# Sixteen-head attention: keys masked in place of queries, scores as 32-row products in four banks, values query-major, and a new order of the two sequences

## The chip, the cores and the metric

The kernel is one launch on the 8 cores of one Trainium2 chip. The batch of 16 sequences is split two to a core; no core talks to another, and all run the same program on their own data. The metric is the device time in microseconds (us) of the slowest core.

## What is computed

The reference is a decoder stack of four layers on `x` of shape (16, 128, 128): 16 sequences of 128 tokens with 128 features. Each layer adds an attention block, a second (mostly cross-) attention block and a feed-forward block to the residual. Five of these blocks are the same at heart: softmax attention with 16 heads of 8 features each. They differ in where queries and keys come from:

- `L0_attn`: a window of 32 on either side, queries = keys = values = the normalised input, no projections
- `L0_xattn`: 77 context tokens as keys, with a mask added to the scores
- `L1_attn`: projected queries, keys and values with rotary positions
- `L1_xattn`: 77 context tokens, no mask
- `L2_attn`: for each head only the 25 queries with the largest spread of scores over 35 sampled keys get attention; the others get the mean of the values

```python
x = x + _L0_attn_ref(_layernorm(x), ...)          # window, then its own feed-forward part
x = x + _L0_xattn_ref(_layernorm(x), ctx, ctx, mask, ...)
x = x + _L0_ffn_ref(_layernorm(x), ...)           # 8 experts, top 1
x = x + _L1_attn_ref(_layernorm(x), ...)          # rotary
x = x + _L1_xattn_ref(_layernorm(x), ctx, ctx, ...)
x = x + _L1_ffn_ref(_layernorm(x), ...)           # quantised, low rank added
x = x + _L2_attn_ref(_layernorm(x), ...)          # top 25 queries per head
x = x + _L2_xattn_ref(...); x = x + _L2_ffn_ref(...)
x = x + _L3_attn_ref(...); x = x + _L3_xattn_ref(...); x = x + _L3_ffn_ref(...)
```

The other blocks have code of their own, which the change leaves as it is but for the order.

## The kernel before

Each core holds its two sequences as two **streams**, 0 and 1. A stream owns four of the eight PSUM banks and a set of SBUF tiles (`xn`, `qT`, `masked`, `p`, `pT`, ...). For every block and every engine there is a generator that issues instructions and yields between pieces; waits are on counting semaphores of the stream. `weave` joins the two streams of one engine: the table `TURNS` says, engine by engine, how many pieces of stream 0 come next, then how many of stream 1, and so on. So the order on each engine is fixed by numbers written in the file, and an instruction that waits holds back everything behind it, of both streams. `HUMS` are strings of 0 and 1 that say at which places TensorE runs a product of zeros whose result nobody reads (`hum_pe`, L409).

In a 16-head block the heads are taken in four **quarters** of four heads. Features of head h lie on partitions 8h to 8h+7 of `qT` and `kT`, so the four heads of a quarter fill 32 partitions. The steps of one quarter t are:

1. Score (`score_pe`, L457): one fp32 product over all 128 partitions. `qz[:, t]` is the query tile with all partitions but the quarter's 32 set to zero; `kTx[:, j]` is the key tile with only the rows of every fourth head kept. The 4 x 128 (or 4 x 77) columns are the quarter's four heads. Quarters use banks 0 and 1 in turn, so quarter t waits until quarter t-2 has been subtracted. The window block adds a second product in bf16 with the window's mask (L459).
2. VectorE takes the maximum (L534) and subtracts it (L538); ScalarE takes the exponential in place (L522).
3. Turn (`turn_pe`, L468): four transposes of `p` into bank 2; ScalarE copies them to `pT` (L516).
4. Value (`value_pe`, L477): four products with 32 columns of `vx` as weights (8 features and a column of ones, and what follows), one to each group of 32 output partitions of bank 3.
5. ScalarE copies the result, transposed as it is, to `ovT` (L512).
6. Back (`back_pe`, L484): a product with the constant `pack` turns it to query-major, 36 columns to a quarter.

After quarter 3 VectorE divides by the sum (L705, L715), TensorE transposes (L581), ScalarE adds the bias (L648), TensorE applies the output weights (L585) and VectorE adds to `x` (L427).

The masked tiles are made by `keys_act` (cross blocks: four ScalarE instructions, L597, with a bias table `kb4` set up on GpSimd), by `keys_dve` (the others: four VectorE instructions, L604), and by `queries_dve` (all blocks: four VectorE instructions, L609). In `L1_attn` the two rotary sums (L660) are on VectorE. In `L2_attn` the sampled keys are masked by four VectorE instructions (L1214), and their scores are already taken as four 32-row products, one to a bank (L1179).

An fp32 product shows as two records, each with its load of weights; a transpose shows as one.

## Time and profile before

| | us |
|---|---|
| median of 3 runs | 342.19 |
| lowest, highest | 341.81, 342.24 |
| the profiled execution, span of its slowest core (1) | 340.5 |
| spans of the eight cores in it | 333.3 to 340.5 |
| TensorE busy | 293.5 (86%) |
| VectorE busy | 206.8 (61%) |
| ScalarE busy | 155.1 (46%) |
| GpSimd busy | 34.5 (10%) |

Times come from the page of core 1 and from questions to its trace. A busy TensorE is one whose records cover the time, also with latency, and also at half its clock; the granted clock stands as a share of 2.4 GHz (1.00) in the views by stretch, 0.50 being 1.2 GHz. No engine is busy throughout, so what bounds the kernel is read from the chain of work that ended last, and in a stage from who waits there. The five 16-head blocks with their joins take about 17 to 40, 49 to 68, 123 to 161, 154 to 182 and 206 to 246 us of the span; streams overlap in them, and where two blocks overlap the stretches do.

### The profile page before, as it was taken

Reading aid. Unit: us, or ns where it says so; the run is one execution under the profiler, and the core shown is the slowest. Engines: PE = TensorE matmul, PEld = TensorE weight load, DVE = VectorE, ACT = ScalarE, POOL = GpSimd, SP = SyncE. Lnnn points to the kernel's source line nnn. Section 1 sums busy time; section 2 is a strip of 40 time slices with the busy share of each in tenths; the row PEclk is TensorE's granted clock in tenths of the full one; section 3 lists DMA queues with packets and bytes.
Section 4 is the critical chain, followed back from the end, with each engine's and each line's share of the span. In section 5 each row is a group of like instructions: output and inputs, shape, how many; then the busy total and the mean of one; then the engine's idle time right before and its main releaser. Section 6 shows DMA issues by size and latency. Waiting matters only on the chain.

```text
span 340.5 us, 5471 instructions; the slowest of 8 cores (333.3 to 340.5 us)
## 1 busy us (share of the span) xinstructions
PE 293.5 (86%) x1925; PEld 206.7 (61%) x1925; DVE 206.8 (61%) x713; ACT 155.1 (46%) x447; POOL 34.5 (10%) x71
## 2 busy tenths in 40 slices
PE   8279878889999987998998987798899888978985
PEld 3036555569989983555663454446667674748874
DVE  2367569645776548865543348996368233547986
ACT  1036556633776850474753112744366543233331
POOL 1120140030000000000001111001024110000000
PEclk9859999956999998997895559996999975597998
DMA  6499980000000006300000000000000000000000
GB/s 147 157 329 333 312 309 7 2 0 0 2 2 2 2 0 231 142 1 0 2 2 1 0 0 1 2 0 2 0 2 2 2 0 0 0 2 0 3 0 15
DMA packets 4352, 17.14 MB, mean 50 GB/s; under 512 B 1123, under 2 KB 2019, under 8 KB 3558
## 3 DMA queue, kind: packets, MB, share of 16 engines
q1 hardware_dynamic: 4326, 16.81, 14.8%
q8 instruction: 15, 0.25, 0.3%
q14 instruction: 11, 0.09, 0.1%
HBM read 16.68 MB, written 0.13 MB: 49 GB/s over the span
## 4 chain that ended last, share of the span: by engine, by line
PE 60%; DVE 20%; ACT 9%; issue 4%; DMA 3%; POOL 2%; SPq 1%; DVEq 0%; ACTq 0%
PE ps L457 8%; PE ps L468 6%; PE ps L877 5%; PE ps L878 5%; PE ps L849 5%; PE ps L409 3%; DMA idx_i<-in_idx 3%; PE ps L477 3%; PE ps L414 3%; PE ps L1072 2%; DVE acc L1030 2%; PE ps L423 1%; DVE p L538 1%; DVE val L986 1%; PE ps L1286 1%
## 5 line engine op out<-in xcount | busy, mean ns | idle before, releaser
L392 POOL TENSOR_TENSOR rstd<-ve,neghalf 128x1 f32<-128x1 f32 x36 | 19.9, 552 | 253.5 <-DVE ve L388 253.5
L457 PE MATMUL ps<-masked 128*128 128x512 f32 (+1 forms) x80 | 40.1, 598 | 4.1 <-DVE masked L609 4.1
L877 PE MATMUL ps<-xnT,w_all 128*128 128x128 f32 x192 | 41.3, 299 | 1.3 <-DVE hT L989 1.3
L878 PE MATMUL ps<-xnT,w_all 128*128 128x128 f32 x192 | 40.0, 293 | 0.0
L849 PE MATMUL ps<-w_all,hT 128*128 128x128 f32 x192 | 33.4, 286 | 4.5 <-DVE acc L1030 4.3
L877 PEld LDWEIGHTS ps<-xnT,w_all 128*128 128x128 f32 x192 | 31.6, 207 | 3.0 <-DVE hT L989 1.8
L917 ACT ACTIVATE sg<-ps,gate_half 128x128 f32<-128x128 f32 x64 | 24.2, 378 | 18.2 <-PE ps L878 17.9
L878 PEld LDWEIGHTS ps<-xnT,w_all 128*128 128x128 f32 x192 | 31.9, 208 | 0.0
L534 DVE TENSOR_REDUCE smx<-ps 128x4 f32<-128x512 f32 (+1 forms) x40 | 24.0, 601 | 12.1 <-PE ps L457 6.5
L516 ACT COPY pT<-ps 128x512 f32<-128x512 f32 (+1 forms) x40 | 23.3, 584 | 17.5 <-PE ps L468 17.3
L468 PE MATMUL ps<-consts,p 128*128 128x128 f32 (+1 forms) x160 | 26.8, 295 | 5.1 <-ACT p L522 4.8
L849 PEld LDWEIGHTS ps<-w_all,hT 128*128 128x128 f32 x192 | 27.1, 196 | 6.7 <-DVE acc L1030 6.6
L409 PE MATMUL ps<-zeros_bf 128*128 128x512 bf16 x57 | 27.8, 514 | 1.7 <-DVE wt L1055 1.2
L468 PEld LDWEIGHTS ps<-consts,p 128*128 128x128 f32 (+1 forms) x160 | 18.7, 151 | 13.5 <-ACT p L522 10.2
L983 DVE SCALAR_TENSOR_TENSOR hT<-sg,val 128x128 f32<-128x128 f32 x64 | 17.4, 289 | 14.3 <-ACT val L918 13.7
L538 DVE TENSOR_TENSOR p<-ps,smx 128x512 f32<-128x512 f32 (+1 forms) x40 | 24.1, 604 | 1.1
L918 ACT ACTIVATE val<-ps,cols 128x128 f32<-128x128 f32 x64 | 24.2, 378 | 0.0
L418 ACT COPY xnT<-ps 128x128 f32<-128x128 f32 x26 | 6.8, 266 | 38.0 <-PE ps L414 37.9
L522 ACT ACTIVATE p<-p 128x512 f32<-128x512 f32 (+1 forms) x40 | 22.1, 561 | 4.2 <-DVE p L538 4.1
L414 PE MATMUL ps<-consts,xn 128*128 128x128 f32 x26 | 9.5, 375 | 11.8 <-DVE xn L396 11.7
L457 PEld LDWEIGHTS ps<-masked 128*128 128x128 f32 x80 | 13.7, 203 | 8.6 <-issue 3.7
L477 PE MATMUL ps<-pT,vx 128*32 128x128 f32 (+1 forms) x320 | 16.9, 289 | 1.9 <-ACT pT L516 1.9
(285 smaller groups left out, 501.4 us busy)
## 6 DMA issues: line engine op xcount, KB each, us to landing
w_all<-in_w SPq DMA_DIRECT2D x4, 1536.0 KB, 17.9
w_all<-in_w SPq DMA_DIRECT2D x1, 3076.0 KB, 11.8
w_all<-in_w SPq DMA_DIRECT2D x1, 2048.0 KB, 32.7
w_all<-in_w SPq DMA_DIRECT2D x5, 256.0 KB, 23.8
w_all<-in_w SPq DMA_DIRECT2D x1, 768.0 KB, 28.7
w_all<-in_w SPq DMA_DIRECT2D x1, 512.0 KB, 5.8
w_all<-in_w SPq DMA_DIRECT2D x1, 400.0 KB, 27.4
wt<-in_qw SPq DMA_DIRECT2D x1, 384.0 KB, 21.9
```

The lines of the kernel that those rows point to most:

```text
L409: nc.tensor.matmul(z.bank[bank], zeros_bf[:, 0:128], zeros_bf[:, :], start=True, stop=True)
L457: ins = nc.tensor.matmul(dst, z.qz[:, t, :], z.kTx[:, :, 0:c.nk], start=True, stop=not c.window)
L468: ins = nc.tensor.transpose(z.bank[2][0:c.nk, j * S:(j + 1) * S], z.p[:, t, j * c.nk:(j + 1) * c.nk], ident)
L477: ins = nc.tensor.matmul(z.bank[3][32 * j:32 * j + 32, 0:S], z.vx[0:c.nk, first:first + 32], z.pT[0:c.nk, t, j, :], start=True, stop=True)
L516: nc.scalar.copy(z.pT[0:c.nk, t - 1, :, :].rearrange("p j s -> p (j s)"), z.bank[2][0:c.nk, :]).then_inc(z.sem["pt_ready"], 1)
L534: nc.vector.tensor_reduce(z.smx[:, t, :], sv, AX.X, ALU.max).then_inc(z.sem["s_max"], 1)
L538: nc.vector.tensor_tensor(z.p[:, t, 0:4 * c.nk].rearrange("p (j k) -> p j k", j=4), sv, z.smx[:, t, :].unsqueeze(2).broadcast_to([128, 4, ...
L849: ins = nc.tensor.matmul(z.bank[3][:, 0:D], z.hT[:, e % 2, b, :], m.weights(i, "out"), start=(b == 0), stop=(b == m.nb - 1))
L877: nc.tensor.matmul(gate_ps, m.weights(j, "gate"), z.xnT, start=True, stop=True)
L878: nc.tensor.matmul(value_ps, m.weights(j, "value"), z.xnT, start=True, stop=True).then_inc(z.sem["f_psum"], 1)
L917: nc.scalar.activation(z.sg[:, j % 2, :], gate_ps, ACT.Tanh, scale=0.5, bias=gate_half[:, e * 8 + 4 + b:e * 8 + 5 + b])
L918: nc.scalar.activation(z.val[:, j % 2, :], value_ps, ACT.Identity, bias=col("L0f_b1", e * 8 + b)).then_inc(z.sem["sg_ready"], 1)
```

## The change

It rewrites the 16-head blocks and the order table:

- **Scores.** `score_pe` issues all four quarters at once, as products over 32 partitions each (`queries(z)[rs, :]` against `kTx[rs, :, :]`), quarter t into bank t, and signals once. The zero-filled query tiles and their 40 VectorE instructions are gone.
- **Masked keys.** `keys_dve` makes `kTx` with one VectorE instruction on 4 x nk columns, the key bias included where there is one. In cross blocks this moves the work from ScalarE (16 instructions) to VectorE, ahead of `xn`. `kb4` is gone.
- **Window.** The mask is put in the bank ahead of the scores for quarters 0 to 2 and behind for quarter 3. The keys are read from bank 3, from a second transpose of `xn`.
- **Turn.** Quarter t is transposed into its own bank t.
- **Values.** `pT` of a head is the weight and 9 columns of `vx` move over it, so the result is query-major at once, in bank 0. The copies `ovT` and the `pack` products are gone (40 each). The number of value products stays at 160, with full 128-column weights.
- **Rotary sums** go to GpSimd (`rope_pool`), and all four rotary products on VectorE come before the masked keys.
- **`L2_attn`.** Projections of keys and values are issued ahead of the sampled scores; sampled keys are masked by one instruction; the mean and the selection use bank 1.
- **Output bias** is issued ahead of the wait for the divided result, in bank 3.
- **Order.** `TURNS` is new on all engines for the whole program, and `HUMS` has 49 ones where it had 57.

```diff
-        def score_pe(pe, c, at, z, t):
-            if t == 0:
-                pe.wait_ge(*at("k_ready", 4))
-            pe.wait_ge(*at("qz_ready", t + 1))
-            if t >= 2:
-                pe.wait_ge(*at("s_sub", t - 1))
...
-            dst = z.bank[t % 2][:, 0:4 * c.nk]
-            ins = nc.tensor.matmul(dst, z.qz[:, t, :], z.kTx[:, :, 0:c.nk], start=True, stop=not c.window)
...
+        def score_pe(pe, c, at, z):
+            for t in range(QUARTERS):
+                rs = slice(32 * t, 32 * t + 32)
+                first = not c.window or t == 3
+                ins = nc.tensor.matmul(z.bank[t][:, 0:4 * c.nk], c.queries(z)[rs, :], z.kTx[rs, :, 0:c.nk],
+                                       start=first, stop=not c.window or t < 3)
             ins.then_inc(z.sem["s_psum"], 1)
...
         def turn_pe(pe, c, at, z, t):
             pe.wait_ge(*at("p_ready", t + 1))
-            if t >= 1:
-                pe.wait_ge(*at("pt_ready", t))
             for j in range(HQ):
-                ins = nc.tensor.transpose(z.bank[2][0:c.nk, j * S:(j + 1) * S], z.p[:, t, j * c.nk:(j + 1) * c.nk], ident)
+                ins = nc.tensor.transpose(z.bank[t][0:c.nk, j * S:(j + 1) * S], z.p[:, t, j * c.nk:(j + 1) * c.nk], ident)
...
                 first = (HQ * t + j) * VW
-                ins = nc.tensor.matmul(z.bank[3][32 * j:32 * j + 32, 0:S], z.vx[0:c.nk, first:first + 32],
-                                       z.pT[0:c.nk, t, j, :], start=True, stop=True)
-            ins.then_inc(z.sem["o_psum"], 1)
-
-        def back_pe(pe, c, at, z, t):
-            pe.wait_ge(*at("ov_ready", t + 1))
-            nc.tensor.matmul(z.bank[3][:, S + t * OW:S + (t + 1) * OW], z.ovT[:, t, :], const("pack"),
-                             start=True, stop=True).then_inc(z.sem["ob_psum"], 1)
+                ins = nc.tensor.matmul(z.bank[0][:, first:first + VW], z.pT[0:c.nk, t, j, :],
+                                       z.vx[0:c.nk, first:first + VW], start=True, stop=True)
+            if t == QUARTERS - 1:
+                ins.then_inc(z.sem["o_psum"], 1)
...
-        def keys_dve(c, z, src):
-            for j in range(HQ):
-                nc.vector.tensor_scalar(z.kTx[:, j, :], src, heads4[:, j:j + 1], None, ALU.mult).then_inc(z.sem["k_ready"], 1)
-
-        def queries_dve(z, src):
-            for t in range(QUARTERS):
-                nc.vector.tensor_scalar(z.qz[:, t, :], src, const("quarters")[:, t:t + 1], None,
-                                        ALU.mult).then_inc(z.sem["qz_ready"], 1)
+        def keys_dve(dve, c, at, z, src, sem):
+            own = (heads4s if c.mask else heads4).unsqueeze(2).broadcast_to([128, HQ, c.nk])
+            dve.wait_ge(*at(sem, 1))
+            if c.window or c.kind == "rope":
+                nc.vector.tensor_tensor(z.kTx[:, :, 0:c.nk], src.unsqueeze(1).broadcast_to([128, HQ, c.nk]), own,
+                                        ALU.mult).then_inc(z.sem["k_ready"], 1)
+            else:
+                nc.vector.scalar_tensor_tensor(out=z.kTx[:, :, 0:c.nk], in0=src.unsqueeze(1).broadcast_to([128, HQ, c.nk]),
+                                               scalar=col(c.pre + "_bk"), in1=own, op0=ALU.add,
+                                               op1=ALU.mult).then_inc(z.sem["k_ready"], 1)
...
+        def rope_pool(pool, at, z):
+            pool.wait_ge(*at("rope", 2))
+            nc.gpsimd.tensor_tensor(z.kT, z.rope[:, 0, :], z.rope[:, 1, :], ALU.add).then_inc(z.sem["kT_ready"], 1)
+            yield
+            pool.wait_ge(*at("rope", 4))
+            nc.gpsimd.tensor_tensor(z.qT, z.rope[:, 2, :], z.rope[:, 3, :], ALU.add).then_inc(z.sem["q_ready"], 1)
+            yield
...
-HUMS = ['01111111110011111111010000010011010111111000',
-        '11000100011101111111011101100111100101111011']
+HUMS = ['100000111100101111101000000010111011101111',
+        '111011101011111100111000000001010110111111']
```

Two places of the new order. First, TensorE in `L1_attn`, from the first scores of stream 1 on; the digit behind a name is the stream, L457 and L459 are scores, L468 and L472 turns, L477 and L480 values, L484 the `pack` product. Before:

```order
L457 MATMUL ps<-masked1 128x512 x2
L414 MATMUL ps<-consts,xn0 128x128
L409 MATMUL ps<-zeros_bf 128x512
L566 MATMUL ps<-xnT0,w_all 128x128 x2
L569 MATMUL ps<-xnT0,w_all 128x128 x2
L571 MATMUL ps<-w_all,xnT0 128x128
L468 MATMUL ps<-consts,p1 128x128 x4
L457 MATMUL ps<-masked1 128x512
L477 MATMUL ps<-pT1,vx1 32x128 x4
L468 MATMUL ps<-consts,p1 128x128 x4
L484 MATMUL ps<-consts,ovT1 128x36
L457 MATMUL ps<-masked1 128x512
```

After:

```order
L459 MATMUL ps<-masked1,qT1 128x512 x4
L419 MATMUL ps<-consts,xn0 128x128
L561 MATMUL ps<-xnT0,w_all 128x128 x2
L564 MATMUL ps<-xnT0,w_all 128x128 x2
L566 MATMUL ps<-w_all,xnT0 128x128
L472 MATMUL ps<-consts,p1 128x128 x8
L480 MATMUL ps<-vx1,pT1 128x9 x4
L472 MATMUL ps<-consts,p1 128x128 x4
L459 MATMUL ps<-masked0,qT0 128x512 x4
L480 MATMUL ps<-vx1,pT1 128x9 x4
```

The stream's scores stand together ahead of everything of its softmax, and a quarter is left with a turn and a value.

Second, VectorE in `L0_attn`, from the normalisation of stream 0 to the second subtraction. Before:

```order
L396 TENSOR_SCALAR xn0<-x,mv0,rstd0 128x128
L604 TENSOR_SCALAR masked0<-xnT0,consts 128x128 x4
L609 TENSOR_SCALAR masked0<-xnT0,consts 128x128 x4
L396 TENSOR_SCALAR xn1<-x,mv1,rstd1 128x128
L534 TENSOR_REDUCE smx0<-ps 128x4
L538 TENSOR_TENSOR p0<-ps,smx0 128x512
L604 TENSOR_SCALAR masked1<-xnT1,consts 128x128 x4
L609 TENSOR_SCALAR masked1<-xnT1,consts 128x128 x4
L534 TENSOR_REDUCE smx0<-ps 128x4
L538 TENSOR_TENSOR p0<-ps,smx0 128x512
```

After:

```order
L401 TENSOR_SCALAR xn0<-x,mv0,rstd0 128x128
L401 TENSOR_SCALAR xn1<-x,mv1,rstd1 128x128
L607 TENSOR_TENSOR masked0<-ps,consts 128x512
L607 TENSOR_TENSOR masked1<-ps,consts 128x512
L520 TENSOR_REDUCE smx0<-ps 128x4
L523 TENSOR_TENSOR p0<-ps,smx0 128x512
L520 TENSOR_REDUCE smx0<-ps 128x4
L523 TENSOR_TENSOR p0<-ps,smx0 128x512
```

The masked keys of stream 0 now stand behind `xn1`, where they stood ahead of it, and sixteen instructions have become two.

## Rows read from the trace of the kernel before

**Rows 1.** The page's head, and busy time by engine
```profile
span 340.5 us, 5471 instructions; the slowest of 8 cores (333.3 to 340.5 us)
PE 293.5 (86%) x1925; PEld 206.7 (61%) x1925; DVE 206.8 (61%) x713; ACT 155.1 (46%) x447; POOL 34.5 (10%) x71
```
**Rows 2.** The page's chain that ended last: shares by engine, then by line
```profile
PE 60%; DVE 20%; ACT 9%; issue 4%; DMA 3%; POOL 2%; SPq 1%; DVEq 0%; ACTq 0%
PE ps L457 8%; PE ps L468 6%; PE ps L877 5%; PE ps L878 5%; PE ps L849 5%; PE ps L409 3%; DMA idx_i<-in_idx 3%; PE ps L477 3%; PE ps L414 3%; PE ps L1072 2%; DVE acc L1030 2%; PE ps L423 1%; DVE p L538 1%; DVE val L986 1%; PE ps L1286 1%
```
**Rows 3.** Stretches of the five blocks: us, busy by engine, clock, DMA share, GB/s
```profile
17.00:40.00 23.00, 20.21 (x136) 11.19 (x136) 14.62 (x32) 11.75 (x28) 2.49 (x6) 0.84 0.97 324
49.00:68.00 19.00, 16.13 (x141) 10.93 (x141) 15.15 (x44) 12.27 (x34) 1.06 (x2) 1.00 0.07 25
123.00:161.00 38.00, 32.18 (x212) 20.20 (x211) 26.58 (x79) 16.73 (x44) 1.74 (x3) 0.91 0.22 84
154.00:182.00 28.00, 24.55 (x170) 15.54 (x169) 14.27 (x46) 16.48 (x45) 1.72 (x4) 0.81 0.01 1
206.00:246.00 40.00, 33.80 (x224) 21.14 (x221) 29.64 (x102) 18.96 (x42) 1.64 (x3) 0.91 0.00 1
```
**Rows 4.** Groups by line and shape, TensorE: count, busy us, mean ns, idle before
```profile
L457 PE MATMUL ps<-masked 128*128 128x512 f32 x48 | 28.2, 679 | 3.3 <-DVE masked L609 3.3
L468 PE MATMUL ps<-consts,p 128*128 128x128 f32 x96 | 16.2, 296 | 4.3 <-ACT p L522 4.0
L484 PE MATMUL ps<-consts,ovT 128*128 128x36 f32 x80 | 12.9, 253 | 0.4 <-ACT ovT L512 0.4
```
**Rows 5.** Groups by line and shape, VectorE
```profile
L538 DVE TENSOR_TENSOR p<-ps,smx 128x512 f32<-128x512 f32 x24 | 16.6, 690 | 0.8
L534 DVE TENSOR_REDUCE smx<-ps 128x4 f32<-128x512 f32 x24 | 16.4, 684 | 8.1 <-PE ps L459 5.1 <-PE ps L457 2.8
L609 DVE TENSOR_SCALAR masked<-qT,consts 128x128 f32<-128x128 f32 x32 | 7.0, 280 | 3.3 <-ACT qT L635 3.2
L1214 DVE TENSOR_SCALAR f<-ps,cols,consts 128x35 f32<-128x35 f32 x8 | 1.9, 299 | 1.6 <-PE ps L1168 1.6
```
**Rows 6.** Order in time, weight loads in `L0_xattn` at full clock: start, us
```profile
57.04 0.30 PEld L457 LDWEIGHTS ps<-masked 128*128 128x128 f32 x2
57.76 0.16 PEld L477 LDWEIGHTS ps<-pT,vx 77*32 77x32 f32 x8 [0.42 <-ACT pT L516]
58.12 0.87 PEld L468 LDWEIGHTS ps<-consts,p 128*77 128x77 f32 x8 [0.20 <-ACT p L522]
58.95 0.30 PEld L484 LDWEIGHTS ps<-consts,ovT 128*128 128x128 f32 x2
...
63.62 0.52 PEld L484 LDWEIGHTS ps<-consts,ovT 128*128 128x128 f32 x4
```
**Rows 7.** Order in time, TensorE in `L2_attn`: four 32-row products
```profile
215.91 0.52 PE L1179 MATMUL ps<-f,qT 32*128 32x140 f32 x8
```
**Rows 8.** Order in time, VectorE in `L0_attn`
```profile
18.23 0.47 DVE L396 TENSOR_SCALAR xn<-x,mv,rstd 128x128 f32<-128x128 f32 x1 [5.67 <-POOL rstd L392]
...
35.85 0.69 DVE L538 TENSOR_TENSOR p<-ps,smx 128x512 f32<-128x512 f32 x1
...
38.83 0.34 DVE L396 TENSOR_SCALAR xm<-on,mv,rstd 128x128 f32<-128x128 f32 x1 [0.66 <-POOL rstd L392]
40.05 0.26 DVE L705 RECIPROCAL rec<-ps 128x16 f32<-128x16 f32 x1 [0.88 <-PE ps L484]
```
**Rows 9.** Order in time, VectorE: end of `L1_attn` for its second stream
```profile
160.35 0.29 DVE L427 TENSOR_TENSOR x<-x,ps 128x128 f32<-128x128 f32 x1 [0.75 <-PE ps L585]
```
**Rows 10.** A stretch at the start of `L0_ffn`
```profile
69.00:72.00 3.00, 2.83 (x10) 2.29 (x11) 1.19 (x7) 0.63 (x2) 1.80 (x1) 0.50 0.00 0
```
**Rows 11.** Instructions of L512: ns min/median/max, first and last start
```profile
L512 ACT COPY ovT<-ps x40: 247/266/271, 25.1 to 240.7; 128x128 f32<-128x128 f32 x40
```
**Rows 12.** Order in time, GpSimd: a sum of two 128x128 tiles
```profile
194.73 0.45 POOL L1139 TENSOR_TENSOR xs<-x,xn 128x128 f32<-128x128 f32 x1
```

248 lines of the change are left out of this document (117 added, 131 removed), and 44 rows, old and new, of the table TURNS.

## The prediction

> **What bounds the kernel now.** I read the head of the page first: TensorE is covered 86% of the span, VectorE 61%, ScalarE 46% [rows 1]. That would make TensorE the bound if cover were work, but its records hold latency and half-clock time. So the chain that ended last comes second: TensorE has 60% of it, VectorE 20%, ScalarE 9%; by line the score products (L457) have 8%, which is 27 us, the turns (L468) 6%, the value products (L477) 3% [rows 2]. These are lines of the five 16-head blocks; the experts' products (L877, L878, L849) have 5% each and are not touched. Third I read the stretches of the five blocks, in sum 148 us with some overlap [rows 3]: in none is an engine busy all the time, TensorE is at 16 to 34 us of 19 to 40, VectorE at 15 of 19 in `L0_xattn` and 30 of 40 in `L2_attn`, and 27 of 38 in `L1_attn`. So most blocks run on a chain that passes between the engines, `L0_xattn` is near both TensorE and VectorE, and the front part of `L2_attn` goes at VectorE's pace. What else the reader should see is who ends VectorE's idle time ahead of the maximum: in 7.9 of 8.1 us it is a score product or its window mask [rows 5]. A change that gives VectorE its scores early pays there.
>
> **The change part by part.** Five blocks with two streams of four quarters make 40 quarters.
>
> *Scores.* Before, a 512-column product takes 28.2 / 24 = 1.18 us, with the half-clock stretches in it [rows 4]; scaled by the clock of 0.84 to 0.91 in these stretches [rows 3] that is 1.05 us at full clock (my estimate). A 308-column one takes 57.76 - 57.04 = 0.72 us from its load to the next [rows 6]. After, a stream has one set of four. No row of before shows 32-row products of 512 columns, but one shows 32-row products of 140 columns, four to four banks: eight records in 0.52 us [rows 7]. One after another they would take no less than 4 x 140/512 x 1.05 = 1.15 us, so they run side by side. I take a set at the price of one product, 1.05 or 0.72 us; the bounds are that and four products. Removed per block: six products, 6.3 us or 4.3 us of TensorE.
>
> *Values.* Before, a quarter's value takes 58.12 - 57.76 = 0.36 us, since four groups of output columns run side by side [rows 6], and the `pack` product 0.22 (two records at the 0.11 us spacing below). After, it is four fp32 products with full 128-column weights and 9 columns to move, and the load sets the pace. The nearest rows are the four loads of two `pack` products, 0.52 us in all with 0.19 for the last, thus one load in 0.11 us [rows 6]; eight make 0.88 us. The 36 columns of those rows are four times the 9 here, so this may be high; the bounds are 0.58 (no change) and 1.76 (half clock). Added: 0.88 - 0.58 = 0.30 us a quarter, 2.4 us a block. A turn stays at 0.42 us.
>
> So TensorE falls by 6.3 - 2.4 = 3.9 us in a block of 128 keys and by 4.3 - 2.4 = 1.9 us in one of 77. In the chain the `ovT` copy (0.27 us [rows 11]) and the `pack` product leave, and the longer value takes their place: a quarter's tail is about even, and ScalarE is 40 x 0.27 = 10.7 us freer, which costs nothing and gives nothing where it was idle anyway.
>
> *Masks.* 40 query masks at 0.28 us [rows 5] leave VectorE, 11.2 us; 24 key masks leave it too, 6.7 us. Ten wide ones come: a 512-column instruction with two inputs takes 0.69 us (the subtraction is the nearest row [rows 5]), a 308-column one 308/512 of that and a little, 0.48. In `L0_xattn` and `L1_xattn` the wide one is new work for VectorE and stands ahead of `xn`, so it delays the transposition by up to 0.48 us a stream; the query masks that it pays for stood behind it, 1.12 us.
>
> *Rotary sums.* Two of 0.28 us a stream leave VectorE, two of 0.45 [rows 12] come on GpSimd, which is idle there; the queries' sum runs beside the key mask. Nothing on the path, or +0.2.
>
> Now the blocks, against the profiled 340.5 us.
>
> `L0_attn`: -2.6. Stream 1's `xn` still comes at 18.2, behind a DMA that the change leaves, and the masked keys of stream 0 now stand behind it. From there: 18.7, mask 0.7, a set at half clock 1.7, so VectorE starts its maxima at 21.1. It then needs 8 x (0.68 + 0.69) = 11.0 us [rows 5] and 0.6 for stream 0's division between, and ends at 32.7, where the last subtraction of before ended at 36.5 [rows 8]: -3.8. Its tail to L705 (36.5 to 40.05) stays. But the last turn of stream 1 now stands behind the transposition of stream 0's `xm`, and the feed-forward of stream 0 behind stream 1's last values; I give back 1.2.
>
> `L0_xattn`: -1.9. TensorE and VectorE are both near full; VectorE loses 8 x 0.28 - 2 x 0.48 = 1.3 us, TensorE 1.9.
>
> `L1_attn`: -4.9. TensorE's 3.9, and 1.0 ahead of the first score, which waited for four key masks and a query mask (1.4 us) and now for one instruction (0.7) and no longer for a second rotary round between them. The bounds are 3.9 and 7.3; the latter if all of VectorE's lost 11 us of waiting but the 4 of the joins went.
>
> `L1_xattn`: -2.5. TensorE's 1.9, and 0.6 for the copy and `pack` hop in the last quarter, since here the chain is bare.
>
> `L2_attn`: -4.0. VectorE loses 16 x 0.28 = 4.5 us of masks for 2 x 0.69, and 8 x 0.30 = 2.4 us on samples [rows 5] for 2 of about 0.35: 4.8 in all. Of that the front part, where it sets the pace, has most; I take 4.0.
>
> *Clock and order.* The granted clock falls to 0.50 behind stretches with little on TensorE, and `L0_ffn` starts so [rows 10]. The blocks get sparser in products, and eight zero products are gone. I count one more stretch as long as that row, 3 us, in a part that TensorE bounds: +1.5. The new order of the seven other blocks is taken at nothing, between -7 (half of the some 14 us at 0.50 at the start of `L0_ffn` no longer lost, as both streams now reach it together) and +7 (as much lost anew).
>
> Sum: 2.6 + 1.9 + 4.9 + 2.5 + 4.0 = 15.9 off, 1.5 on: 340.5 - 14.4 = 326.1. The median of the runs stands 1.7 above that span, so I predict 327.8 us.
>
> TensorE's page of the Trainium skill ("TensorE: Matmul & The Clock Gate", Part 3, measured speedup) gives four K=32 products of 512 columns as 3.07 times as fast together, not four times. By it a set would be 4 x 1.05 / 3.07 = 1.37 us, an estimate from that page, and the ten sets at most 3 us longer in all: 331. Which of the two holds, the 512-column sets of after will show; none ran before.
>
> **The rivals.**
>
> *Slower: the clock stays low in the blocks.* What a quarter leaves on TensorE is transposes and loads with 9 columns behind them, and before had a full product there. If the clock is at 0.50 there, a turn and a value take 2 x (0.42 + 0.88) = 2.6 us, 21 us a block of eight quarters where 10.4 were needed, and TensorE becomes the bound: some 6 us more a block over my forecast, 30 in all, 358. It decides from about two and a half blocks on, where the 14 to 16 us are used up; three or four blocks give 346 to 352. For it: the clock was at 0.81 in `L1_xattn` and 0.84 in `L0_attn` even with the score products [rows 3]. Against it: 1.00 in `L0_xattn` with TensorE covered 16 of 19 us, and turns and loads keep it covered as well as before. The same page says (Part 4, PE-mode transpose) that transposes do not count as busy for the clock as products do; by that rule this rival would be likelier, and no run here shows turns alone.
>
> *Much faster.* If besides the blocks the start of `L0_ffn` is at full clock, 7 us more go, and if `L1_attn` reaches its bound 2.4 more: 318.
>
> *The row products do not run side by side.* A set would be 4.2 us or 2.9 us, all of it ahead of the stream's first maximum: 4.2 - 1.05 = 3.2 us for six sets, 2.2 for four, 28 in all, of which half beside the other stream's work: 342. Against it the row of 0.52 us.
>
> *The value products eat it.* Nothing but TensorE's chain counts, and +2.4 a block is on it while the freed score time was beside VectorE's work: five blocks give -2 or -3 in all: 338 to 341. For it: L457's share of the chain is 27 of the 40 us that it takes, not all.
>
> **How the numbers follow.** Forecast 327.8 with a range of its own of 320 to 336: 0.52. Much faster, 318: 0.13. Values eat it, 338 to 341.5: 0.12, all but 0.02 of it faster by over 0.2%. Row products one by one, 342: 0.03, a third to each side and to none. Clock low in the blocks, 346 to 358: 0.20, of which 0.01 ends within 0.2%. A measurement of this kernel tells 0.2% (0.7 us) from no change. So faster 0.77, same 0.03, slower 0.20. The range of 313 to 350 leaves out about 0.1 above and less than 0.05 below.
>
> **What would show it.** Steps right: the 512-column sets of L459 take about 1.1 us at full clock for eight records; the loads of L480 stand 0.11 us apart, about 0.9 us a quarter; VectorE's idle time ahead of the maximum drops from 8.1 us to under 3; the chain's share of scores falls under 3% and that of turns and values together rises; `L1_attn` ends for its second stream some 9 us earlier than 160.4 [rows 9], and half of the gain is there by then. Wrong: a granted clock under 0.8 in the blocks (the slower rival), sets of 3 us or more, or a gain that is there at 180 us and gone at the end, which the new order of the unchanged blocks would have taken.

## The result, and the profile after

| | median of the runs, us | profiled execution, us | its slowest core's span, us |
|---|---|---|---|
| before | 342.2 | 342.2 | 340.5 |
| after | 377.7 (373.9 to 380.3) | 373.9 | 372.1 |

The change makes the kernel slower: ratio 1.099, 95% interval 1.092 to 1.105. I had predicted 327.8, with a range of 313 to 350. The sign is wrong and the time lies outside the range. Here and below, ratios and their intervals compare only executions in which neither half of the chip ran slow, while times are medians over all executions, so the two can differ a little.

The page of the kernel after, its head, the granted clock and the chain that ended last:

```profile
span 372.1 us, 5111 instructions; the slowest of 8 cores (364.3 to 372.1 us)
...
PE 328.6 (88%) x1839; PEld 260.5 (70%) x1839; DVE 196.9 (53%) x649; ACT 139.4 (37%) x389; POOL 36.5 (10%) x72
...
PEclk9695865557999995655555556555769596579999
...
PE 68%; DVE 17%; ACT 5%; issue 4%; POOL 2%; DMA 2%; SPq 1%; POOLq 0%; DVEq 0%; ACTq 0%
```

Against [rows 1, 2], VectorE and ScalarE did less, as planned, and TensorE did more: 328.6 us for 293.5, though it has 86 records fewer. Its share of the chain went from 60% to 68%. The clock row says why its work takes longer: wherever a 16-head block behind `L0_attn` stands it reads 5 (1.2 GHz) or little more.

The costliest groups of the page that answer to [rows 4, 5]:

```profile
L480 PEld LDWEIGHTS ps<-vx,pT 128*128 128x128 f32 (+1 forms) x320 | 63.3, 295 | 3.6 <-issue 2.6
L480 PE MATMUL ps<-vx,pT 128*128 128x9 f32 (+1 forms) x320 | 61.1, 323 | 0.3 <-ACT pT L505 0.3
...
L472 PE MATMUL ps<-consts,p 128*128 128x128 f32 (+1 forms) x160 | 38.4, 391 | 0.6 <-ACT p L501 0.6
...
L505 ACT COPY pT<-ps 128x512 f32<-128x512 f32 (+1 forms) x40 | 23.2, 582 | 39.7 <-PE ps L472 39.5
...
L520 DVE TENSOR_REDUCE smx<-ps 128x4 f32<-128x512 f32 (+1 forms) x40 | 23.8, 598 | 8.9 <-PE ps L459 8.6
```

For the last one, the row of the kernel before with all 40 instructions ([rows 5] has the 24 of 128 keys alone):

```profile
L534 DVE TENSOR_REDUCE smx<-ps 128x4 f32<-128x512 f32 (+1 forms) x40 | 24.0, 601 | 12.1 <-PE ps L457 6.5 <-PE ps L459 5.1
```

and the row of the kernel after for those 24:

```profile
L520 DVE TENSOR_REDUCE smx<-ps 128x4 f32<-128x512 f32 x24 | 16.2, 680 | 6.8 <-PE ps L459 6.8
```

The value products (L480) are now the largest group of all. The turns (L472) are the same 160 records as before and are busy 38.4 us for 26.8. VectorE's wait ahead of the maximum shrank only from 12.1 to 8.9 us (from 8.1 to 6.8 for 128 keys), and ScalarE waits 39.5 us for turns.

Where the time went is seen by blocks. I cut both executions, on their slowest cores, at the moments at which the second stream has its `x`. Columns: the stretch, its length, busy time and records of TensorE, of its weight loads, VectorE, ScalarE, GpSimd, then the granted clock, DMA share and GB/s. The kernel before, `L0_xattn`, `L1_attn`, `L1_xattn`, `L2_attn`, `L2_xattn`:

```profile
49.60:74.40 24.80, 20.87 (x158) 14.47 (x158) 17.51 (x53) 14.14 (x39) 3.73 (x4) 0.89 0.03 11
...
128.60:160.60 32.00, 27.40 (x175) 15.95 (x176) 24.10 (x69) 14.47 (x36) 1.09 (x2) 0.90 0.26 99
160.60:182.10 21.50, 19.64 (x148) 12.67 (x146) 10.71 (x35) 13.61 (x35) 1.64 (x3) 0.82 0.01 2
...
207.90:245.70 37.80, 31.98 (x213) 20.24 (x213) 27.67 (x98) 18.50 (x41) 1.64 (x3) 0.91 0.00 1
245.70:274.20 28.50, 26.61 (x241) 19.95 (x238) 16.02 (x47) 15.77 (x34) 7.15 (x11) 1.00 0.01 2
```

The kernel after, the same five blocks:

```profile
46.80:77.40 30.60, 26.62 (x126) 23.15 (x122) 14.66 (x39) 8.91 (x21) 1.09 (x2) 0.55 0.05 17
...
133.80:166.80 33.00, 30.50 (x159) 25.22 (x157) 18.86 (x44) 11.06 (x23) 3.96 (x6) 0.63 0.25 96
166.80:196.80 30.00, 29.07 (x133) 24.66 (x132) 11.50 (x34) 11.27 (x24) 1.19 (x3) 0.50 0.00 1
...
222.20:269.30 47.10, 42.29 (x199) 32.65 (x197) 26.03 (x83) 15.87 (x31) 1.64 (x3) 0.58 0.00 1
269.30:307.00 37.70, 32.30 (x232) 24.82 (x232) 15.79 (x46) 14.16 (x33) 7.25 (x11) 0.77 0.00 1
```

The differences are 5.8, 1.0, 8.5, 9.3 and 9.2 us. With the four stretches not shown (`L0_attn` with its feed-forward -2.8, `L0_ffn` +2.2, `L1_ffn` -0.4, from `L2_ffn` on -1.1) they make 31.7 us, which is the whole difference of 369.7 and 338.0 us at the last `x`. Two things stand out: in the four attention blocks TensorE is covered as well as before or better while its clock is at 0.50 to 0.63, and `L2_xattn`, whose code is unchanged, loses 9.2 us.

The eight cores run the same instructions on their own data, so the other seven tell how far one core can be trusted. Each cut at its own moments, in the same two executions:

| lowest to highest of eight cores | before, us | clock | after, us | clock |
|---|---|---|---|---|
| `L0_attn` with its feed-forward | 45.4 to 49.6 | 0.86 to 0.96 | 46.3 to 51.6 | 0.77 to 0.83 |
| `L0_xattn` | 24.4 to 24.8 | 0.86 to 0.92 | 29.3 to 30.7 | 0.54 to 0.61 |
| `L1_attn` | 31.8 to 32.8 | 0.84 to 0.95 | 31.7 to 33.0 | 0.62 to 0.66 |
| `L1_xattn` | 19.1 to 21.5 | 0.82 to 1.00 | 25.5 to 30.1 | 0.50 to 0.63 |
| `L2_attn` | 37.4 to 40.6 | 0.78 to 0.91 | 41.8 to 50.3 | 0.54 to 0.67 |
| `L2_xattn` | 28.5 | 1.00 | 37.7 to 40.4 | 0.70 to 0.77 |

The losses in `L0_xattn`, `L1_xattn`, `L2_attn` and `L2_xattn` are there on every core. The 2.8 us gained in `L0_attn` are not: there the spread between cores is larger than the difference.

What a turn and a value take is read from TensorE's timeline of the kernel after, first at full clock (20 to 30 us, 0.98):

```profile
23.16 1.04 PE L480 MATMUL ps<-vx,pT 128*128 128x9 f32 x8
24.06 1.07 PE L472 MATMUL ps<-consts,p 128*128 128x128 f32 x8
24.97 1.03 PE L480 MATMUL ps<-vx,pT 128*128 128x9 f32 x8
```

and at 0.50:

```profile
60.34 1.71 PE L480 MATMUL ps<-vx,pT 77*128 77x9 f32 x8
61.90 1.11 PE L472 MATMUL ps<-consts,p 128*77 128x128 f32 x4
62.81 1.71 PE L480 MATMUL ps<-vx,pT 77*128 77x9 f32 x8
```

A quarter's values take 24.06 - 23.16 = 0.90 us at full clock and 61.90 - 60.34 = 1.56 us at half. A turn takes half of 24.97 - 24.06, 0.46 us, and 62.81 - 61.90 = 0.91 us. The two value rows differ in more than the clock: the first reads 128 rows, the second 77. The row for 77 rows at full clock (0.81 us to what follows) stands below, with the zero products. A set of four score products at 0.50 takes 237.47 - 235.44 = 2.03 us (in `L2_attn`):

```profile
235.44 2.09 PE L459 MATMUL ps<-masked,qT 32*128 32x512 f32 x8 [0.50 <-DVE cand L688]
237.47 1.97 PE L472 MATMUL ps<-consts,p 128*128 128x128 f32 x8
```

### The profile page after: what moved, and what is told of

Read it like the earlier page. It is cut to its first block, busy times and chain, and to the rows that moved or that the text cites. A ratio compares the mean times of both kernels' runs of the same rounds, so it can differ in the third digit from the quotient of the medians.

```text
span 372.1 us, 5111 instructions; the slowest of 8 cores (364.3 to 372.1 us)
## 1 busy us (share of the span) xinstructions
PE 328.6 (88%) x1839; PEld 260.5 (70%) x1839; DVE 196.9 (53%) x649; ACT 139.4 (37%) x389; POOL 36.5 (10%) x72
## 4 chain that ended last, share of the span: by engine, by line
PE 68%; DVE 17%; ACT 5%; issue 4%; POOL 2%; DMA 2%; SPq 1%; POOLq 0%; DVEq 0%; ACTq 0%
PE ps L480 14%; PE ps L472 8%; PE ps L871 4%; PE ps L872 3%; PE ps L843 3%; PE ps L459 3%; PE ps L414 3%; PE ps L1066 2%; PE ps L1270 2%; PE ps L419 2%; PE ps L1275 2%; DMA idx_i<-in_idx 2%; PE ps L1319 2%; DVE val L980 2%; DVE p L523 1%
## 5 line engine op out<-in xcount | busy, mean ns | idle before, releaser
L480 PEld LDWEIGHTS ps<-vx,pT 128*128 128x128 f32 (+1 forms) x320 | 63.3, 295 | 3.6 <-issue 2.6
L480 PE MATMUL ps<-vx,pT 128*128 128x9 f32 (+1 forms) x320 | 61.1, 323 | 0.3 <-ACT pT L505 0.3
L397 POOL TENSOR_TENSOR rstd<-ve,neghalf 128x1 f32<-128x1 f32 x36 | 19.8, 549 | 272.4 <-DVE ve L393 272.4
L871 PE MATMUL ps<-xnT,w_all 128*128 128x128 f32 x192 | 39.7, 290 | 1.8 <-DVE hT L983 1.4
L472 PE MATMUL ps<-consts,p 128*128 128x128 f32 (+1 forms) x160 | 38.4, 391 | 0.6 <-ACT p L501 0.6
L872 PE MATMUL ps<-xnT,w_all 128*128 128x128 f32 x192 | 38.6, 284 | 0.0
L505 ACT COPY pT<-ps 128x512 f32<-128x512 f32 (+1 forms) x40 | 23.2, 582 | 39.7 <-PE ps L472 39.5
L843 PE MATMUL ps<-w_all,hT 128*128 128x128 f32 x192 | 31.6, 282 | 4.4 <-DVE acc L1024 4.0
L472 PEld LDWEIGHTS ps<-consts,p 128*128 128x128 f32 (+1 forms) x160 | 29.7, 221 | 4.8 <-issue 2.5
L871 PEld LDWEIGHTS ps<-xnT,w_all 128*128 128x128 f32 x192 | 30.5, 200 | 3.3 <-DVE hT L983 2.1
L872 PEld LDWEIGHTS ps<-xnT,w_all 128*128 128x128 f32 x192 | 30.6, 201 | 0.0
L414 PE MATMUL ps<-zeros_bf 128*128 128x512 bf16 x49 | 25.4, 535 | 0.0
L698 DVE RECIPROCAL rec<-ps 128x16 f32<-128x16 f32 x10 | 2.6, 258 | 34.0 <-PE ps L480 34.0
L432 DVE TENSOR_TENSOR x<-x,ps 128x128 f32<-128x128 f32 x16 | 4.6, 287 | 23.9 <-PE ps L594 15.6
```

The lines of the kernel that those rows point to most:

```text
L414: nc.tensor.matmul(z.bank[bank], zeros_bf[:, 0:128], zeros_bf[:, :], start=True, stop=True)
L472: ins = nc.tensor.transpose(z.bank[t][0:c.nk, j * S:(j + 1) * S], z.p[:, t, j * c.nk:(j + 1) * c.nk], ident)
L480: ins = nc.tensor.matmul(z.bank[0][:, first:first + VW], z.pT[0:c.nk, t, j, :], z.vx[0:c.nk, first:first + VW], start=True, stop=True)
L505: nc.scalar.copy(z.pT[0:c.nk, t - 1, :, :].rearrange("p j s -> p (j s)"), z.bank[t - 1][0:c.nk, :]).then_inc(z.sem["pt_ready"], 1)
L843: ins = nc.tensor.matmul(z.bank[3][:, 0:D], z.hT[:, e % 2, b, :], m.weights(i, "out"), start=(b == 0), stop=(b == m.nb - 1))
L871: nc.tensor.matmul(gate_ps, m.weights(j, "gate"), z.xnT, start=True, stop=True)
```

## The experiments

Theories at the start: (1) the light value products take TensorE's clock away; (2) their weight loads cost by themselves; (3) the scores or the new order are to blame. All times are medians; before was 342.6 to 344.5 in the same rounds. Stretches are those of the slowest core of one execution unless the text says otherwise. I name the runs by what they change.

### Each part alone, on the kernel before

**Values query-major, nothing else.**

```diff
-                ins = nc.tensor.matmul(z.bank[3][32 * j:32 * j + 32, 0:S], z.vx[0:c.nk, first:first + 32],
-                                       z.pT[0:c.nk, t, j, :], start=True, stop=True)
+                ins = nc.tensor.matmul(z.bank[3][:, S + first:S + first + VW], z.pT[0:c.nk, t, j, :],
+                                       z.vx[0:c.nk, first:first + VW], start=True, stop=True)
...
-                    back_pe(pe, c, at, z, t - 2)
...
-                    nc.scalar.copy(z.ovT[:, t - 2, :], z.bank[3][:, 0:S]).then_inc(z.sem["ov_ready"], 1)
```

> The kernel before with one part of the change: the value products query-major (transposed probabilities as weights, 9 columns each), no ovT copy and no pack product; scores, masks and order as before. Theory 1 (the light value products take the clock away): the granted clock in L0_xattn and L1_xattn falls from 1.00 and 0.81 to 0.5 to 0.7, and the time is 352 to 368 us. Theory 2 (the four weight loads cost by themselves, the clock stays): value quarter 0.9 us at full clock for 0.6, clock in the blocks as before within 0.05, time 341 to 346. Theory 3 (scores or the new order are to blame): 338 to 343, the copy and the pack hop gone.

Measured 372.5 us, 28 more than before. The stretches of `L0_xattn`, `L1_attn`, `L1_xattn` and `L2_attn`:

```profile
53.50:82.30 28.80, 25.13 (x142) 20.61 (x142) 17.70 (x53) 12.07 (x31) 3.73 (x4) 0.80 0.01 1
138.40:173.20 34.80, 30.83 (x159) 21.28 (x160) 24.08 (x69) 12.46 (x28) 1.09 (x2) 0.85 0.23 91
173.20:199.50 26.30, 23.38 (x132) 18.36 (x130) 10.75 (x35) 11.57 (x27) 1.64 (x3) 0.76 0.01 1
225.90:274.80 48.90, 44.35 (x195) 31.75 (x197) 28.03 (x98) 16.61 (x33) 1.76 (x3) 0.69 0.00 1
```

The time is 4 us above the range of theory 1, but the clock fell only in part: by 0.05 to 0.09 in three blocks and by 0.22 in `L2_attn`, which alone lost 11.1 us. On three of the other cores `L2_attn` kept 0.91 and took 38.8 to 38.9 us. The price at full clock is 40 x (0.90 - 0.58) = 13 us of TensorE (0.58 is the old value and `pack` of [rows 6]); I put the rest down to the clock, which is argued from the stretches and not measured apart.

**32-row score products, one quarter at a time**, in their old places and banks, and the same with the keys masked by one wide VectorE instruction in the three blocks in which VectorE masks them.

```diff
-            pe.wait_ge(*at("qz_ready", t + 1))
...
-            ins = nc.tensor.matmul(dst, z.qz[:, t, :], z.kTx[:, :, 0:c.nk], start=True, stop=not c.window)
+            rs = slice(32 * t, 32 * t + 32)
+            q = z.xnT if c.window else z.qT
+            ins = nc.tensor.matmul(dst, q[rs, :], z.kTx[rs, :, 0:c.nk], start=True, stop=not c.window)
```

> The kernel before with another part alone: each quarter's score product has 32 rows of the queries and of the masked keys, one quarter at a time in its old place and bank; the four query masks leave VectorE. Values, pack and order as before. Theory 1: the products stream as many columns, so only if it is rows that hold the clock does it fall; by theory 1 as it stands (values) clock as before, time 334 to 341 with VectorE 11 us less busy. Theory 3 (fewer rows take the clock away): clock in the blocks down by 0.2 or more, time 350 to 365.

> The kernel before with the row products and, in the three blocks where VectorE masks the keys, one wide instruction for four. Values and order as before. If the gain that was forecast from VectorE's masks is there when the value products stay, 330 to 339; if VectorE's masks were off the path, 340 to 343; if the row products take the clock away, above 350.

Measured 396.6 us (ratio 1.155, 1.147 to 1.164) and 398.5 (1.159, 1.151 to 1.166): 52 and 54 us more than before, more than any theory had said. The second kernel's stretches of `L0_xattn`, `L1_attn` and `L1_xattn`, in which everything but the row count and VectorE's masks is as before:

```profile
65.10:97.90 32.80, 29.64 (x160) 20.10 (x158) 16.29 (x46) 14.30 (x39) 3.73 (x4) 0.54 0.00 1
152.60:195.70 43.10, 39.57 (x175) 22.39 (x176) 21.64 (x50) 14.58 (x36) 1.09 (x2) 0.58 0.18 74
195.70:226.70 31.00, 29.40 (x148) 17.99 (x146) 10.19 (x32) 13.83 (x35) 1.64 (x3) 0.50 0.01 1
```

and one of its products, which now takes 20.18 - 18.18 = 2.00 us:

```profile
18.18 2.07 PE L462 MATMUL ps<-masked,xnT 32*128 32x512 f32 x2
20.18 0.61 PE L464 MATMUL ps<-window_bf,ident_bf 128*128 128x512 bf16 x1
```

TensorE is covered 29.6 of 32.8 us and yet has the lower clock. As many products move as many columns; only the rows that they read went from 128 to 32, and in the 96 that went the queries had been zero. The Trainium skill ("TensorE: Matmul & The Clock Gate", Part 1) says that the clock follows how busy TensorE has been; by cover these stretches are as busy as before (0.90 of the time for 0.84), so the trace doesn't bear that out where busy means covered. Theory 3, for the scores, is the one that these two runs show. That the wide key mask brings nothing here is plain from the two medians. The eight cores agree: `L0_xattn` 32.3 to 32.8 us at 0.54 to 0.56, `L1_xattn` 30.9 us at 0.50 on each. `L0_attn` with its feed-forward, not shown, takes 59.2 to 66.2 us for 45.4 to 49.6, so a good part of the 52 us is in a block that after does not lose.

**Both parts, in the old order.**

> The kernel before with both parts, still in its own order of pieces and with its own zero products. If the new order and the four-bank sets are to blame, about the sum of the two runs alone and not over 345. If the two parts together do what after does, 365 to 385 and a clock near 0.5 in all five blocks.

Measured 430.9 us (ratio 1.252, 1.247 to 1.256), far above both ranges that I had given. The two parts alone add 28 and 52 us, together 86.5: they add up and a little more. So the 377.7 of after are already the result of something that gives back 53 us. The four-bank sets are the likely cause, by the estimate at the end of the part on why the prediction was wrong; no run has the sets in the old order, and the new order and the other parts of the change stand in the same 53 us.

**64 rows.** The product reads the half of the rows that holds its quarter; query masks as before.

```diff
+            rs = slice(64 * (t // 2), 64 * (t // 2) + 64)
-            ins = nc.tensor.matmul(dst, z.qz[:, t, :], z.kTx[:, :, 0:c.nk], start=True, stop=not c.window)
+            ins = nc.tensor.matmul(dst, z.qz[rs, t, :], z.kTx[rs, :, 0:c.nk], start=True, stop=not c.window)
```

> The kernel before with score products that read 64 of the 128 rows (the half that holds the quarter), everything else, the query masks and the order too, as before. The same columns, the same number of products. If the clock follows the rows in use, it stands between before (0.82 to 0.91 in the blocks) and the 32-row run (0.50 to 0.58), and the time between 343 and 397 us: 350 to 385. If only 32-row products are bad or the masks' removal was the cause of the 52 us, 341 to 346.

Measured 385.1 us (ratio 1.122, 1.113 to 1.131). The same three blocks:

```profile
65.80:99.80 34.00, 30.72 (x158) 20.91 (x158) 17.88 (x54) 14.15 (x39) 3.73 (x4) 0.55 0.00 1
153.70:187.20 33.50, 29.65 (x175) 17.15 (x176) 24.35 (x68) 14.46 (x36) 1.09 (x2) 0.87 0.24 95
187.20:219.30 32.10, 30.56 (x147) 18.59 (x145) 11.12 (x34) 13.82 (x35) 1.64 (x3) 0.50 0.01 1
```

Here nothing but the rows read differs from before, not one instruction of another engine, and 42 us are lost. All eight cores show it: `L0_xattn` 34.0 us at 0.55 to 0.56, `L1_attn` 33.5 to 33.6 at 0.87 to 0.88, `L1_xattn` 32.1 at 0.50. The time lies between 128 rows (343) and 32 rows (397), nearer to 32; by blocks it is rather one or the other, `L1_attn` nearly as before, `L0_xattn` and `L1_xattn` as with 32. Whether it is the number of rows that counts, or that a product uses a part of them at all between products that use all, these runs don't tell apart.

### One part undone, on the kernel after

**Values in column groups again** (transposed, copied by ScalarE, packed), scores as four-bank sets of 32-row products, order as after; timed twice, on two chips.

```diff
-                ins = nc.tensor.matmul(z.bank[0][:, first:first + VW], z.pT[0:c.nk, t, j, :],
-                                       z.vx[0:c.nk, first:first + VW], start=True, stop=True)
+                ins = nc.tensor.matmul(z.bank[t][32 * j:32 * j + 32, 2 * S:3 * S], z.vx[0:c.nk, first:first + 32],
+                                       z.pT[0:c.nk, t, j, :], start=True, stop=True)
...
+                        nc.scalar.copy(z.ovT[:, u, :], z.bank[u][:, 2 * S:3 * S]).then_inc(z.sem["ov_ready"], 1)
```

> The kernel after with the value products of before (32-column groups side by side, transposed, copied by ScalarE and packed); scores as 32-row sets. Theory A: the clock stays near 0.5 in the blocks, since the scores stay; only TensorE's time for values falls, from 1.56 to about 1.2 us a quarter at half clock with pack, and hops come back: 362 to 376 us. Theory B: the clock comes back and with it most of the forecast, 332 to 350 us.

> The same values in columns with the new order to the end (350.7 us in its first run). If the new order costs L2_xattn 7 us and no more, 342 to 348 us here, 7 us behind the other; if it costs nothing, both agree within 1 us. The clock ahead of L2_attn, where the two kernels are the same instructions in the same order, shows how far one execution's blocks scatter.

Measured 350.7 us (ratio 1.008, 1.004 to 1.013) and 349.3 (1.009, 1.003 to 1.014). 27 of the 35 us are gone by undoing the values alone: in after's own order and with its 32-row sets, the value products are the larger part of the loss. A four-product set at full clock, from `L1_attn` (24.8 us there, clock 0.99, against 32.0 before):

```profile
140.30 1.14 PE L460 MATMUL ps<-masked,qT 32*128 32x512 f32 x8 [0.83 <-POOL qT L674]
141.38 0.43 PE L481 MATMUL ps<-pT,vx 128*32 128x128 f32 x8
```

Four products in 141.38 - 140.30 = 1.08 us. The expectation A, that the clock would stay near 0.5, holds on the slowest core in `L0_xattn` (0.52) and `L1_xattn` (0.50) but not in `L1_attn` (0.99) and `L2_attn` (0.72). The other cores of the first execution correct that reading. `L1_xattn` on the slowest core:

```profile
154.70:181.40 26.70, 25.70 (x149) 16.03 (x148) 11.51 (x35) 13.24 (x32) 1.26 (x3) 0.50 0.00 1
```

on another, with five more like it:

```profile
153.80:174.10 20.30, 19.11 (x148) 11.92 (x148) 11.54 (x34) 12.34 (x32) 1.25 (x3) 0.75 0.00 1
```

and on the eighth:

```profile
150.50:167.80 17.30, 15.64 (x148) 9.97 (x148) 11.28 (x35) 11.98 (x32) 1.23 (x3) 0.96 0.01 1
```

`L0_xattn` takes 21.7 to 21.8 us at 0.81 on three cores and 26.7 to 27.4 at 0.51 to 0.59 on five, `L1_attn` 24.8 to 26.3 at 0.84 to 0.99, `L2_attn` 36.8 to 40.0 at 0.72 to 0.85. So with the old values the clock comes back for the most part, as expectation B said, and stays near a half in one block on some cores. Where four 32-row products run side by side, all rows are in use at once, which may be why sets harm less than single products; that is argued and not shown.

**Full rows in the sets**, with and without the old values. One wide VectorE instruction a stream makes the zero-filled queries.

```diff
-                ins = nc.tensor.matmul(z.bank[t][:, 0:4 * c.nk], c.queries(z)[rs, :], z.kTx[rs, :, 0:c.nk],
+                ins = nc.tensor.matmul(z.bank[t][:, 0:4 * c.nk], z.qz[:, t, :], z.kTx[:, :, 0:c.nk],
```

> The kernel after with zero-filled queries again (one wide VectorE instruction a stream in place of the four of before), so that the four score products of a set have all 128 rows, one after another in their four banks; everything else as after. Theory A (products with all rows in use hold the clock, 32-row ones do not): the clock in the blocks rises from 0.5 to over 0.8, the longer sets (4.2 us for 1.1) are more than paid, 345 to 362 us. Theory B (the 9-column value products and their loads keep it low whatever the scores are): clock at 0.5 to 0.6, the sets cost 6 to 8 us a stream at half clock, 385 to 420 us.

> The kernel after with both old forms put back into its own order of pieces: values in column groups, zero-filled queries and 128-row score products, the four of a set one after another in four banks. With values in columns, full rows should bring the clock to over 0.85 in the blocks if rows hold it; the sets cost 3.1 us more a stream and block at full clock, 10 x 3.1 = 31 us of which VectorE's wait hides a part: 350 to 372 us. If the clock stays under 0.7 with all rows in use, 380 to 400, and rows are not what decides.

Measured 417.4 us (ratio 1.216) and 393.0 (1.140), both slower than the same kernel with 32 rows. The first lies in the range of theory B, though its clock (0.61 to 0.70) is above what B said; the second lies in a range that I had tied to a clock under 0.7, and it was at 0.74 to 0.86. The clock does rise (table below), but VectorE now waits for a whole set of long products. Its row of the second kernel:

```profile
L534 DVE TENSOR_REDUCE smx<-ps 128x4 f32<-128x512 f32 (+1 forms) x40 | 23.9, 599 | 46.1 <-PE ps L462 45.9
```

45.9 us for 8.6 in after. The four-bank set and the rows belong together: a set pays only with 32 rows.

The eight combinations (time of all runs, then the granted clock on the slowest core of one execution in `L0_xattn`, `L1_attn`, `L1_xattn`, `L2_attn`):

| order and banks | rows of a score product | values | time, us | clock |
|---|---|---|---|---|
| before | 128 | columns | 342.2 | 0.89 0.90 0.82 0.91 |
| before | 128 | query-major | 372.5 | 0.80 0.85 0.76 0.69 |
| before | 32 | columns | 398.5 | 0.54 0.58 0.50 0.58 |
| before | 32 | query-major | 430.9 | 0.55 0.53 0.50 0.55 |
| after | 32 | query-major | 377.7 | 0.55 0.63 0.50 0.58 |
| after | 32 | columns | 350.7 | 0.52 0.99 0.50 0.72 |
| after | 128 | query-major | 417.4 | 0.64 0.70 0.61 0.68 |
| after | 128 | columns | 393.0 | 0.77 0.86 0.74 0.82 |

(The third row is the kernel with wide keys.) In each of the four pairs the column form of the values saves 24 to 32 us. In the first three pairs of 128 and 32 rows with the same order and values, 128 rows have the higher clock in every block. In the fourth, columns in after's order, the other cores blur the picture of the slowest: sets of 32 rows have 0.84 to 0.99 in `L1_attn`, 0.75 on most cores in `L1_xattn` and 0.72 to 0.85 in `L2_attn`, sets of 128 rows 0.86 to 0.91, 0.74 to 0.89 and 0.81 to 0.83. Only in `L0_xattn` are full rows clearly ahead (0.77 to 0.85, against 0.51 to 0.59 on five cores).

**Zero products in the blocks.** One or two bf16 products of zeros behind the values of quarters 1 to 3.

```diff
                     value_pe(pe, c, at, z, t - 1)
+                    if t >= 2:
+                        for _ in range(1):
+                            nc.tensor.matmul(z.bank[t - 1], zeros_bf[:, 0:128], zeros_bf[:, :], start=True, stop=True)
```

> The kernel after with one bf16 zero product of 128 rows and 512 columns behind the value products of quarters 1, 2 and 3 of each stream and block (30 in all, 0.21 us each at full clock, 0.43 at half). If it is too little work on all rows that keeps the clock low, it rises in part: 355 to 370 us. If the zeros do nothing for it, they cost 30 x 0.43 = 13 us: 383 to 390.

> The same with two such zero products at each of the 30 places, 60 in all. If zeros hold the clock, 340 to 362 us with a clock over 0.8 in the blocks; if not, 26 us more than after, 396 to 405.

Measured 375.8 and 380.6 us, 2 us less and 3 us more than after's 377.7 on other chips, with ranges (370.7 to 380.9, 373.5 to 385.3) that overlap after's. On the slowest cores the clock in `L0_xattn` (0.54 in both) and `L1_xattn` (0.50 in both) did not move. On others it did. With two products a place, `L1_xattn` took 19.8 us at 1.00 on five of eight cores (25.5 to 30.1 us in after) and 34.4 at 0.50 on three; with one, `L2_attn` took 36.2 to 36.4 us at 0.80 to 0.81 on seven cores (41.8 to 50.3 in after) and 46.5 on the eighth. `L1_xattn` of such a core with two products a place:

```profile
168.00:187.70 19.70, 18.07 (x142) 14.64 (x144) 11.21 (x34) 10.78 (x24) 1.19 (x3) 1.00 0.01 2
```

and one of its value quarters, at full clock:

```profile
172.97 0.96 PE L480 MATMUL ps<-vx,pT 77*128 77x9 f32 x8
173.78 0.64 PE L472 MATMUL ps<-consts,p 128*77 128x128 f32 x4
```

So this dose of zeros holds the clock in some blocks on some cores, never in `L0_xattn` (0.53 to 0.61 on all), and costs time where it doesn't; the time of the slowest core stays the same. A larger dose was not tried.

### The block that lost 9 us with unchanged code

**Zero products of before, and zeros at every place.**

```diff
-HUMS = ['100000111100101111101000000010111011101111',
-        '111011101011111100111000000001010110111111']
+HUMS = ['111111110011111111010000010011010111111000',
+        '000100011101111111011101100111100101111011']
```

> The kernel after with the zero products of before at all 84 places that both have (before's row of marks without its first two, which stood in L0_attn); 54 in place of 49, other places. If the zero products and not the order cost L2_xattn its 9.2 us (28.5 before, 37.7 after, clock 1.00 and 0.77), that block goes to 29 to 32 us and the time to 368 to 372. If it is the order of pieces, or the slow blocks ahead of it, L2_xattn stays over 35 us and the time at 374 to 382.

> The kernel after with the value products of before (as in the run of after with columns, 350.7 us) and with a zero product at all 84 places. If idle TensorE ahead of the blocks is what lets the clock fall, 338 to 346 us with a clock over 0.8 in L0_xattn and L1_xattn (0.52 and 0.50 there); if it falls because of the 32-row products themselves, 0.50 stays in those two blocks, and the time is 346 to 358.

Measured 380.7 us (ratio 1.109, 1.102 to 1.116) and 348.5 (1.014, 1.008 to 1.019). `L2_xattn` took 44.3 and 39.8 us: zeros don't cure it. On the slowest core all zeros had `L0_xattn` at 21.8 us (clock 0.81) and `L1_xattn` at 0.50; but three cores of the kernel with columns alone had that `L0_xattn` too, and three cores with all zeros had `L1_xattn` at 18.4 to 19.1 us, so neither is shown to be the zeros' doing. What all eight cores share is `L1_attn` at 24.8 to 25.1 us and 0.98 to 1.00, where columns alone had 24.8 to 26.3 us.

**The old order from `L2_xattn` on.** Numbers of the order table alone, so that the pieces behind `L2_attn` stand as before, with before's zeros there; first on after, then with values in columns, then with all zeros ahead too, then with full rows in `L2_attn`; the second was timed again on another chip.

> The kernel after with the order of pieces of before, and before's zero products, from L2_xattn to the end; up to there its own. If the new order costs L2_xattn its 9.2 us (it takes 28.5 us in every kernel with before's order and 36 to 46 with after's), that block goes back to 28 to 31 and the time to 366 to 371. If the slower blocks ahead cost it, it stays over 35 us and the time at 375 to 380.

> The same with the value products of before (columns, copy, pack), scores still as 32-row sets in four banks. The run with those values alone had 350.7 us; with L2_xattn at 28.5 in place of 35.9 it is 343 by the order theory, 340 to 346, and 349 to 352 if the order is not to blame.

> As the last, with a zero product at each place ahead of L2_xattn too. The run of columns with all zeros had 348.5 us and 39.8 us in L2_xattn; with 28.5 there, 335 to 341 us, faster than before by over 0.2%. If L2_xattn was slow for another reason, 347 to 350.

> As the run of columns with the old order behind L2_attn, and in L2_attn alone 128-row score products from zero-filled queries. There the set is not ahead of an idle VectorE (it picks the queries in between), and full rows had 37.8 us in that block against 40.0. If rows hold the clock in it, 2 to 4 us faster than that run: 338 to 342. If the set's length counts more, 344 to 350.

> The same kernel as the best one so far (after with the value products of before, and the old order from L2_xattn on), on the same chip as the next: 334 to 340 us, ratio 0.97 to 0.99 against before, with an interval that leaves out 1, if its gain was no chance of one chip.

| kernel | time, us | ratio to before, 95% |
|---|---|---|
| after, old order behind `L2_attn` | 367.1 | 1.061 (1.051 to 1.071) |
| the same with values in columns | 337.0 | 0.971 (0.962 to 0.980) |
| the same, on another chip | 340.8 | 0.980 (0.973 to 0.987) |
| and with all zeros ahead | 344.1 | 1.002 (0.997 to 1.006) |
| the second with full rows in `L2_attn` | 353.8 | 1.019 (1.008 to 1.031) |

The second kernel's stretches of `L0_xattn`, `L1_attn`, `L1_xattn`, `L2_attn` and `L2_xattn`:

```profile
46.10:73.60 27.50, 23.87 (x145) 14.84 (x138) 14.72 (x41) 10.82 (x29) 1.10 (x2) 0.54 0.14 50
129.50:155.60 26.10, 22.45 (x174) 15.03 (x173) 18.84 (x44) 12.21 (x31) 3.96 (x6) 0.84 0.31 122
155.60:175.90 20.30, 19.20 (x149) 11.94 (x148) 11.54 (x35) 12.40 (x32) 1.34 (x3) 0.75 0.00 1
201.30:238.10 36.80, 29.32 (x215) 18.03 (x213) 25.86 (x82) 16.68 (x39) 1.65 (x3) 0.85 0.00 1
238.10:266.80 28.70, 27.05 (x243) 20.40 (x244) 16.21 (x47) 15.71 (x35) 7.15 (x11) 1.00 0.00 1
```

`L2_xattn` takes 28.5 to 28.7 us in every profiled kernel with the old order in it, whatever stands ahead (also with 56.5 us spent in `L2_attn` at 0.55), on all their cores but one (32.3), and 34.7 to 44.3 with the new order. In the round in which both were run on one chip, the kernel with columns took 349.3 us with the new order to the end and 340.8 with the old one there. It is the order, and not the slow blocks ahead, that costs after about 9 us; theory 3 holds for that part. Zeros at every place ahead of `L2_xattn` make the best kernel slower by 7 us, and full rows in `L2_attn` by 17 (that block took 49.0 us for 36.8), both against my expectation.

The best version, values in columns with the sets and wide key masks of after and the old order behind `L2_attn`, beats both kernels: by the ratios 2 to 3% under before, and some 10% under after. The medians over all executions lie 5.7 and 2.0 us under before's in the same round; the mean span of the eight cores is 328.9 and 330.3 us against 336.5. So the gain on cores in general is clearer than the gain on the slowest. Blocks of single cores scatter: this kernel and the one with values in columns have the same instructions in the same order up to `L2_attn`, and over the 32 cores of their four executions `L1_xattn` takes 17.2 to 17.3, 20.3 to 20.4 or 26.7 us, at about 0.96, 0.75 or 0.50.

## Why the prediction was wrong

I had read before as a chain that passes between the engines. After is bound by TensorE near half clock in four of the five blocks (29.1 of 30.0 us covered in `L1_xattn`), so gains on VectorE and ScalarE counted for little there. **Step by step:**

- *A set at the price of one product, 1.05 us:* right, 1.08 us at full clock. The line on `L0_attn` has a set at half clock at 1.7, less than twice 1.05; it takes 2.03. The 1.37 that I had worked out from the Trainium skill's measured speedup ("TensorE: Matmul & The Clock Gate", Part 3) isn't borne out by the row of 1.08.
- *Values 0.88 us a quarter at full clock, turn 0.42:* right as prices (0.90 and 0.46). At half clock I had put the two at 2.6 us together; they take 2.5.
- *`L0_attn` -2.6:* not shown. The slowest cores differ by 2.8 us with the feed-forward included, but over eight cores after is no faster there (46.3 to 51.6 us for 45.4 to 49.6), so the agreement is chance. It is the one of the five blocks that mostly kept its clock (0.77 to 0.83).
- *VectorE's idle time ahead of the maximum from 8.1 to under 3 us:* wrong, 6.8 for the same instructions. A set at half clock takes 2.03 us ahead of the first maximum of a stream.
- *The other signs:* the scores have 3% of the chain, where I had said under 3%; turns and values have risen to 22%; `L1_attn` ends for its second stream at 166.8 us, later than 160.4 and not 9 us earlier; and the sign of the slower rival, a clock under 0.8 in the blocks, is there in four of them.
- *Masks and rotary sums:* VectorE's busy time fell by 9.9 us (206.8 to 196.9). Where TensorE bounds, that brings nothing; the run with 32 rows and wide key masks agrees (398.5 us for 396.6).
- *"I count one more stretch as long as that row, 3 us": +1.5.* **This is the step that failed.** The clock was at 0.50 to 0.63 in four blocks (0.50 to 0.67 over all cores). They came out 7.7, 5.9, 11.0 and 13.3 us above my forecasts for them, 38 us in all. The mis-sizing rests on one sentence of the slower rival, which I held against it: "turns and loads keep it covered as well as before". They did keep TensorE covered (26.6 of 30.6 us), and cover was not what counted. The runs show in its place, first, the 9-column values behind full weight loads: 28 us on their own, 27 us when undone in after, where I had counted 5 x 2.4 = 12 us for them; undone, the clock is back at 0.72 to 0.99 in `L1_attn` and `L2_attn` on every core and at 0.75 to 0.96 in `L1_xattn` on seven of eight. Second, score products that read 32 rows in place of 128, which I had not priced as a matter for the clock: 52 us on their own as single products in the old order. As sets of four with column values they do not make the kernel slower than before (337.0 and 340.8 us with the old order behind `L2_attn`); they go with a clock of 0.51 to 0.59 in `L0_xattn` on five of eight cores, and may be part of why the best kernel is still above 327.8.
- *The new order of the other blocks, 0 with -7 to +7:* outside its bound, +9.9 in the stretches behind `L0_attn`, nearly all of it in one block, `L2_xattn` +9.2, of which the run with the old order there took back about 10 us of time (377.7 to 367.1, on another chip).

The slower rival had the sign and, in the values with few columns, the larger part of the mechanism, at 0.20; its times, 346 to 358, are too low by 20 to 32 us, since it priced turns and values only, and neither the sets at half clock (2.03 us) nor `L2_xattn`. The chances as they are split add up to 0.76 for faster and 0.04 for the same, 0.01 beside what the prediction says.

What gave back so much that after is not at 430 us: the single 32-row product takes 2.00 us at half clock, and six of them leave a block. That is 12.0 us in each of three blocks; in the two with 308 columns, by the ratio of columns, 7.2. In all 50 us, an estimate against the 53 between the kernel with both parts in the old order and after. It counts all of that time as being on the path, and no run has the sets alone in the old order, so the cause is argued and not shown.

What stays open: why cores with the same instructions are granted different clocks in the same block, and how much of the 38 us belongs to the rows. Giving back the rows in after's order also made each set four times as long, so that cost was taken apart cleanly only in the old order.

## What to carry to other kernels

A product that reads a quarter of the rows in the same time is not free on a kernel whose TensorE clock depends on its work: as single products in the old order, reading the rest of the rows, with zeros in the queries, was worth 42 to 52 us here. In four-bank sets it was the other way round: full rows cost 40 to 42 us more. Few columns behind full weight loads cost 27 to 28 us in either order, about half of which shows in the price at full clock. Before a change thins out what TensorE does, price each affected stretch at both clock levels, and take the lower one as the forecast, unless some row shows the full clock over work that reads as few rows. Where a new order also touches blocks whose code stays, take it over block by block: the best kernel here is a mixture of two orders and of two halves of the change. And before a block's clock is explained, look at the same block on the other cores: on the slowest core alone, several readings here would have been wrong.

## What the runs showed of the hardware

- The granted clock doesn't follow TensorE's cover alone. With the same number of products and columns it was 0.89, 0.90, 0.82 in three blocks with 128 rows read, 0.55, 0.87, 0.50 with 64, and 0.54, 0.58, 0.50 with 32; TensorE was covered 84 to 91%, 88 to 95% and 90 to 95% of these stretches. The added rows need not do useful work: in the kernel before, 96 of the 128 query rows of each score product are zero (the key rows beside them are not), and they are all that the 32-row products leave out. In these three blocks the eight cores of the 64-row run agree within 0.1 us.
- Four 32-row products of 512 columns to four banks take as long as one: 1.08 us at full clock; with the clock at 0.50, four take 2.03 and a single one 2.00.
- Four fp32 value products with 128-column weights of 77 rows and 9 columns to move take 0.81 us at full clock and 1.56 at half; of 128 rows, 0.90 at full clock.
- Cores that run the same instructions in one execution are granted different clocks in the same block: `L1_xattn` with column values 17.3 us at 0.96, 20.3 at 0.75 and 26.7 at 0.50. These lengths, to 0.1 us, are the only ones in three further executions too.
- 60 bf16 products of zeros within the blocks had `L1_xattn` at a clock of 1.00 on five of eight cores and at 0.50 on three; 30 had `L2_attn` at 0.80 to 0.81 on seven. The time of the slowest core moved by 2 to 3 us.
